# A bilinear interaction tower: which cross unit is dissolved, and when the pair matrices and layer weights are loaded

## The diff under test

- The dissolved cross unit is (5, 0) and no longer (3, 0). There are still 49 units. The second couple (groups 2 and 3) has four cross units, 2 to 5, and its diagonals are units 6 and 7 and no longer 5 and 6; the third couple has one cross unit less. From unit 15 on the order is as it was.
- The turn of group 2 stands in front of unit 1 and no longer 2, that of group 4 in front of unit 8 and no longer 7.
- Unit 1's matrix products are issued before round 34 of the picking and no longer 35.
- Only the pair matrices of units 0 to 11 are loaded at the start. Those of units 12 to 48 (37 units of 64 KB), the last two blocks of the first layer's weights and the second layer's weights (512 KB each) are issued behind the copies of the second couple; the latter two stood before these copies.
- The second layer's weights have a semaphore of their own, which is waited for in front of the second layer; every even diagonal's product waits for group 5 as well.

```diff
--- before.py
+++ after.py
@@ -20,7 +20,7 @@
 G = P // DIM
 GROUPS = FIELDS // G
 COUPLES = GROUPS // 2
-SPLIT = (3, 0)
+SPLIT = (5, 0)
 UNITS = GROUPS * GROUPS // 2 - 1
 PER_BLOCK = DIM // G
 BLOCKS = -(-UNITS // PER_BLOCK)
@@ -121,6 +121,8 @@
 
 
 HEAD_AFTER = 2
+REST_AFTER = 4
+MATS_EARLY = 4
 W1_EARLY = 5
 
 
@@ -136,7 +138,7 @@
 BY_SCALAR = {14: 0, 33: 1}
 ONES_RING = 2
 
-EARLY_UNIT = {31: 0, 35: 1}
+EARLY_UNIT = {31: 0, 34: 1}
 PIECE_RING = 2
 HOT_BANK = [(0, 1), (2, 3), (4, 5), (6, 7)]
 
@@ -160,7 +162,7 @@
 
 AFTER = {
     "l1": list(range(5, UNITS)),
-    "turn": [2, 7, 17, 23, 31, 39],
+    "turn": [1, 8, 17, 23, 31, 39],
 }
 
 
@@ -298,6 +300,7 @@
         w1_in = sem("w1_in")
         w1_rest_in = sem("w1_rest_in")
         head_in = sem("head_in")
+        w2_in = sem("w2_in")
         gathered = [sem(f"gathered{g}") for g in range(GATHERS)]
         mats_in = [sem(f"mats_in{c}") for c in range(len(MAT_CHUNKS))]
         plane_done = [sem(f"plane_done{o}") for o in range(HOTS)]
@@ -365,7 +368,7 @@
             load_tables(2)
             load_hot_ids(3)
             load_tables(3)
-            for c in range(len(MAT_CHUNKS)):
+            for c in range(MATS_EARLY):
                 load_mats(c)
             sp.dma_start(b1_sb[:], b1).then_inc(head_in, 16)
             sp.dma_start(b2_sb[:], b2).then_inc(head_in, 16)
@@ -374,9 +377,12 @@
             for g in range(GROUPS):
                 if g == HEAD_AFTER:
                     sp.dma_start(w1_sb[:, 0:W1_EARLY, :], w1[:, 0:W1_EARLY, :]).then_inc(w1_in, 16)
+                if g == REST_AFTER:
+                    for c in range(MATS_EARLY, len(MAT_CHUNKS)):
+                        load_mats(c)
                     sp.wait_ge(hot_used, len(ROUND))
                     sp.dma_start(w1_sb[:, W1_EARLY:, :], w1[:, W1_EARLY:, :]).then_inc(w1_rest_in, 16)
-                    sp.dma_start(w2_sb[:], w2).then_inc(head_in, 16)
+                    sp.dma_start(w2_sb[:], w2).then_inc(w2_in, 16)
                 if g >= 2 * MIX_RING:
 
                     sp.wait_ge(prod_done, 2 * UNIT.index((g - 2 * MIX_RING, g - 2 * MIX_RING)) + 2)
@@ -443,7 +449,7 @@
                     act.wait_ge(part_done, k // 2 + 1)
                     if b == 0:
                         if m == 0:
-                            act.wait_ge(head_in, 16 * 4)
+                            act.wait_ge(head_in, 16 * 3)
                         nc.scalar.activation(h1[:, m, :], t_ps[:], ACT.Identity, bias=b1_sb[:, m:m + 1]).then_inc(t_out, 1)
                     else:
                         if m == 0 and part_free[b]:
@@ -492,6 +498,8 @@
                 if u == t:
                     dve.wait_ge(mixed[t], 16 * len(mix_pieces(t)))
                     x_there(dve, t ^ 1)
+                    if t % 2 == 0 and t > 0:
+                        x_there(dve, SPLIT[0])
                     pairs = [sorted(partner(t, u, s) for s in (2 * half, 2 * half + 1)) for half in range(2)]
                     partners = [xt[:, low:high + 1:high - low, :] for low, high in pairs]
                 else:
@@ -628,6 +636,7 @@
                 pe.wait_ge(prod_done, LATE_READ[m])
                 by_columns(y_ps[:, LATE_BANK[m], :], w1_sb[:, BLOCKS - 1, m * P:(m + 1) * P],
                            z_t[:, BLOCKS - 1, :], m not in LATE_PARTS, True).then_inc(l1_done, 1)
+            pe.wait_ge(w2_in, 16)
             for m in range(M1):
                 pe.wait_ge(l1_out, m + 1)
                 for c in range(M2):
```

## The program it belongs to

```python
e = jnp.stack([tbl_0[ids[:, 0]], ..., tbl_39[ids[:, 39]]], axis=1)   # (512, 40, 32)
xi = e[:, iidx, :]           # iidx, jidx = triu_indices(40, k=1)
xj = e[:, jidx, :]
z = einsum('bpd,pde,bpe->bp', xi, bilinear_matrices, xj)             # (512, 780)
h = concatenate([z, dense_ctx], axis=1)
h = maximum(h @ W_top1 + b_top1, 0.0)    # 796 -> 512
h = maximum(h @ W_top2 + b_top2, 0.0)    # 512 -> 256
y = h @ W_top3                           # 256 -> 1
```

## Baseline

| what | value |
|---|---|
| time, median of 3 runs (lowest, highest) | 176.49 us (175.66, 176.54) |
| the profiled execution, its span | 176.31 us, 174.5 us |
| TensorE busy, its granted clock | 168.0 us (96% of the span), 1.0 |
| VectorE busy | 145.4 us (83%) |
| products of the units on VectorE (L505) | 98 of 1.219 us |
| idle of VectorE before L505, put down to the copies `xt<-xt` | 3.8 us in 3 waits, longest 1.8 us |
| first five blocks of the first layer's weights, 1280 KB | 6.6 us from issue to landing |
| last two blocks of them, 512 KB | 4.1 us from issue to landing |
| gathers on GpSimd (L336) | 96 issues, the last one starts at 123.71 us, 2.3 us to landing |
| the six turns (L488) | 0.70 us each, 34.6 us to 132.0 us |

### One profiled run, no edit

One profiled execution on the slowest core, in us unless ns is written; L12 is line 12 of the kernel. 1 busy time (PEld: TensorE's weight loads), 2 busy tenths in 40 slices (PEclk: granted clock), 3 DMA queues, 4 the chain that ended last, 5 costly groups with the idle time before them and its releaser, 6 DMA issues.

```text
span 174.5 us, 4015 instructions
## 1 busy us (share of the span) xinstructions
PE 168.0 (96%) x1710; PEld 53.5 (31%) x1710; DVE 145.4 (83%) x144; ACT 43.6 (25%) x58; POOL 115.1 (66%) x119
## 2 busy tenths in 40 slices
PE   6899999999899999999999999999999999999993
PEld 2234444332232323233223232332323323232220
DVE  1799998896699999899999899999999999993600
ACT  2489993220011210012110021112001121100503
POOL 3777777777777777777777777777899982122000
PEclk9999999999999999999999999999999999999999
DMA  5999987997414711010105640001000660000000
GB/s 144 370 422 398 418 244 212 318 325 215 148 43 122 229 24 18 12 15 15 15 11 128 175 105 15 15 11 19 11 2 19 165 180 4 2 0 4 0 0 0
DMA packets 12698, 19.95 MB, mean 114 GB/s; under 512 B 3828, under 2 KB 6776, under 8 KB 12552
## 3 DMA queue, kind: packets, MB, share of 16 engines
q1 hardware_dynamic: 9144, 18.03, 31.0%
q0 software_dynamic: 3072, 1.58, 5.5%
q10 hardware_dynamic: 464, 0.09, 0.3%
HBM read 11.82 MB, written 0.00 MB: 68 GB/s over the span
## 4 chain that ended last, share of the span: by engine, by line
PE 88%; DVE 4%; ACT 3%; DMA 2%; issue 1%; SPq 0%; DVEq 0%
PE y_ps L551 33%; PE z_ps L622 26%; PE t_ps L522 10%; PE y_ps L565 8%; PE y_ps L522 7%; DVE prod L505 3%; PE t_ps L565 2%; DMA hot_id<-hot_ids 2%; PE z_ps L565 1%; DVE hot L482 1%; ACT plane L408 1%; ACT xt L427 0%; ACT hot_id L465 0%; ACT xt L428 0%; PE t_ps L643 0%
## 5 line engine op out<-in xcount | busy, mean ns | idle before, releaser
L505 DVE TENSOR_TENSOR prod<-y_ps,xt 128x1024 f32<-128x1024 f32 x98 | 114.8, 1219 | 10.8 <-DMA xt<-xt 3.8
L336 POOL DMA_INDIRECT x_rows<-rows,row x96 | 92.1, 959 | 29.2 <-issue 29.0
L551 PE MATMUL y_ps<-xt,m_sb 32*128 32x512 f32 x392 | 61.6, 640 | 0.5 <-issue 0.5
L622 PE MATMUL z_ps<-prod,sel 128*32 128x512 f32 x392 | 52.2, 604 | 0.6 <-issue 0.4
L522 PE MATMUL t_ps<-z_t,table 128*32 128x256 f32 x352 | 27.1, 379 | 0.0
L482 DVE TENSOR_SCALAR hot<-hot_id,number 128x2048 bf16<-128x2048 int16 x34 | 22.9, 751 | 4.1 <-DMA hot_id<-hot_ids 4.1
L551 PEld LDWEIGHTS y_ps<-xt,m_sb 32*128 32x128 f32 x392 | 18.4, 182 | 24.7 <-DVE prod L505 13.7
L522 PEld LDWEIGHTS t_ps<-z_t,table 128*32 128x32 f32 x352 | 11.4, 110 | 26.4 <-issue 26.4
L622 PEld LDWEIGHTS z_ps<-prod,sel 128*32 128x32 f32 x392 | 7.8, 107 | 37.4 <-DVE prod L505 20.1
L565 PE MATMUL y_ps<-hot,plane 128*32 128x512 bf16 x200 | 15.1, 379 | 0.2 <-ACT plane L408 0.2
L344 POOL TENSOR_TENSOR hot_id<-x_rows,hot_id 128x512 f32<-128x512 f32 x6 | 7.6, 1274 | 11.6 <-ACT x_rows L451 11.6
(11 more groups left out here) (39 smaller groups left out, 62.2 us busy)
## 6 DMA issues: line engine op xcount, KB each, us to landing
xt<-xt SPq DMA_DIRECT2D x18, 192.0 KB, 2.5
xt<-xt SPq DMA_DIRECT2D x17, 128.0 KB, 2.4
hot_id<-hot_ids SPq DMA_DIRECT2D x4, 512.0 KB, 6.0
xt<-xt SPq DMA_DIRECT2D x32, 64.0 KB, 2.0
x_rows<-rows,row POOLq DMA_INDIRECT x96, 2.3
table<-hot_tables SPq DMA_DIRECT2D x2, 640.0 KB, 8.4
table<-w SPq DMA_DIRECT2D x1, 1280.0 KB, 6.6
table<-hot_tables SPq DMA_DIRECT2D x2, 512.0 KB, 5.2
```

The lines of the kernel that those rows point to most:

```text
L336: pool.indirect_dma_start(out=x_rows[:, g, c, :], out_offset=None, in_=rows, in_offset=bass.IndirectOffsetOnAxis(ap=row[:, n:n + 1], axis= ...
L505: nc.vector.tensor_tensor(prod[:, k % PROD_UNITS, 2 * half:2 * half + 2, :], y_ps[:, 2 * slot:2 * slot + 2, :], partners[half], ALU.mult). ...
L551: last = nc.tensor.matmul(y_ps[:, 2 * slot + place(t, u, s) % 2, :], m_sb[rows, k, :], xt[rows, moving(t, u, s), :], start=True, stop=True)
L622: last = nc.tensor.matmul(z_ps[s * DIM:(s + 1) * DIM, :], window, prod[:, k % PROD_UNITS, place(*UNIT[k], s), :], start=first, stop=(k == ...
```

## Forecast, written ahead of the run

TensorE was taken to set the pace from unit 6, VectorE before. Waits of 3.0 us plus up to 0.70 us for the hidden turn made 3.7 us at most, say 3.4 us: 173.1 us, between 172.3 and 174.9.

## Timing with the edit

Run time went down by 1.1%.

| | kernel before | kernel after |
|---|---|---|
| time, median of 7 runs (lowest, highest) | 176.49 us (175.66, 177.31) | 174.54 us (174.02, 175.20) |
| ratio to the kernel before, 95% interval | | 0.9894 [0.9863, 0.9926] |
| profiled execution, span | 174.5 us | 172.2 us |

The kernel is 1.95 us faster by the medians; the two profiled executions are 2.3 us apart. The forecast was 173.1 us, between 172.3 and 174.9: the direction and the range held, the range with 0.36 us to spare, and the gain was 0.57 of the 3.4 us forecast.

The account below looks back on a forecast made before the run.

Parts of the forecast that it names:

- Both waits for the copies go: In front of the second couple's two diagonals: VectorE's waits of 1.79 and 1.23 us for copies both vanish.
- They are worth 3.0 us: VectorE's two waits in front of the second couple's diagonals: removing them gains 1.79 + 1.23 = 3.0 us.
- TensorE sets the pace there: From unit 6 on, TensorE's 2.50 us for each unit bounds, against 2.36 us on VectorE; before that VectorE does.
- The hidden turn gives up to 0.7 us more: The turn moves into VectorE's 0.80 us wait for unit 1's products, giving back up to 0.70 us.
- The gathers of the later turns are landed 1 us before they are wanted, the tightest in front of unit 23: Later turns: their gathers land 1 us or so before the turns want them, tightest before unit 23.
- The copies would land at 41 and 45 us, because the turn comes sooner and only one load stands ahead of them: Second couple's copies: landed at about 41 and 45 us, before the diagonals want them at about 44 and 46 us.
- The way to the other side: the matrices share the DMA engines with the copies, which then land 6 us later: Behind the second couple's copies: 2.4 MB of matrices delay them some 6 us, time about 178 us; slower given 0.04.

## Review

### Why the prediction was right in direction and too large in size

The main cause of the gain: two waits are gone. In front of the two diagonal units of the second couple VectorE had waited 1.79 and 1.23 us for partner rows copied within SBUF. In the kernel after they are there in time, and the way from unit 2 to the last copy of the sums takes 121.22 us and not 123.53 us. The whole change took 0.9894 [0.9863, 0.9926] of the time before, 1.95 us less. One more cross unit (2.36 us of VectorE) in front of the diagonals is enough for that: with the other dissolved unit alone, the loads and the turn of group 2 as before, the kernel took 0.9883 [0.9835, 0.9931]. The loads moved alone gave 0.9963 [0.9934, 0.9991], the turn alone 1.0009 [0.9963, 1.0055].

Whether the cross unit is needed as well is open. Moved together, the loads and the turn let SyncE begin the copies at 31.93 us, and no longer at 35.37 us, and in a second profile of the kernel after they were landed by 40.0 us for the first diagonal and 43.6 us for the second. Without the cross unit VectorE would have wanted them at 42.30 and 44.66 us, an estimate from its starts and waits in the kernel before, so these two moves alone might have removed the waits as well. No run has them without the cross unit.

Point by point:

- **Both waits for the copies go.** Right. From unit 2 to unit 9 none of the kernel after's waits is for a copy.
- **They are worth 3.0 us.** Too large; it was the mis-sized term. With the two waits taken out of the kernel before by themselves, the way from unit 2 to the last copy of the sums shrank by 2.36 us, not 3.02 us, and the time to 0.9905 [0.9871, 0.9939], 1.7 us less. While VectorE waited, TensorE had gone on with sums (1.00 us) and pieces of the first layer (0.43 us each). Without the waits VectorE comes to TensorE sooner than that work is done and waits for it: 0.52 us in the kernel after, 0.76 us with the waits taken out. The prediction said itself that TensorE sets the pace there (2.50 us for each unit against 2.36 us on VectorE), and then summed idle time of the other engine.
- **The hidden turn gives up to 0.7 us more.** Wrong: unit 2 began 0 us sooner in one profile of the kernel after, 0.14 us in the other, and 0.26 us with the turn moved alone, whose time did not measurably change. The step that failed was to take VectorE's next work as ready. Unit 2's matrix products stand behind the last round of the picking on TensorE, and VectorE waited 0.38 and 0.96 us for them in the two profiles of the kernel after. With the waits for the first couple's copies taken out as well, unit 1 started at 31.74 us and unit 2 still not before 35.09 us.
- **The gathers of the later turns are landed 1 us before they are wanted, the tightest in front of unit 23.** Wrong in part. The 3.5 MB of matrices and weights that the change sends at 41.5 to 46 us run beside the last gathers of group 4, and the turn in front of unit 8 waited 0.80 us for one in a second profile of the kernel after, and 1.45 us in the kernel after with no copies read by its first four diagonals. In the first profile of the kernel after it did not wait. The prediction went by when gathers are issued, and took the 2.3 us to landing as fixed. With the matrices at the start the wait was gone in both profiles. What it costs on average is not settled: that version took 0.9835 and 0.9879 of the time before, the kernel after 0.9894 and 0.9899, with intervals of about 0.004 on either side.
- **The copies would land at 41 and 45 us, because the turn comes sooner and only one load stands ahead of them.** Right, by 1 us or more to the safe side: in a second profile of the kernel after the last recorded landing of the first diagonal's is at 40.0 us and of the second's at 43.6 us, against starts of the diagonals at 45.11 and 47.59 us. It takes both moves. With only the loads moved, the copies still began at 35.43 us behind the turn, and VectorE waited 0.9 and 3.5 us (0.86 and 2.48 us with the matrices at the start): 14 copies take 9.6 us to issue, and the last one is used 3.6 us after its issue begins. With six copies in place of 14 in the kernel before, the weights still ahead, the waits were 2.25 and 0 us.
- **The way to the other side: the matrices share the DMA engines with the copies, which then land 6 us later.** It did not come. With the loads moved alone the second wait was 3.46 us with the matrices behind the copies and 2.48 us without, but the first of these executions ran at a granted clock of 0.99, so even this 1 us is not shown. The small gathers felt the matrices instead.

The sum: the profiles show 2.36 us for the waits and nothing for the turn, against 2.31 us seen and 3.7 us added up. Both mistakes made the forecast too large, and neither hid the other. The median gain of 1.95 us is 0.36 us less than that between the profiles. Late gathers in some executions would explain it (the second profile of the kernel after, with the wait of 0.80 us, has a span 0.6 us longer), but that is not shown: the cross unit alone and the removed waits alone, without matrices beside the gathers, gained 2.1 us and 1.7 us by their ratios, so the difference is within the scatter.

The Trainium skill's page "DMA: Bandwidth & Descriptors", section "Queues, rings and completion order", says that each DMA engine takes turns between its queues, one packet at a time. By that rule a small gather does not queue behind 3.5 MB of another queue but is slowed by it, and this case's traces agree: 2.3 us at the median, 6.7 us beside the matrices, landed at 50.7 us and so before the last of the matrices issued with it (52.0 us).

### What to carry to other kernels

Idle time of one engine is worth only what the other engine's backlog leaves of it: here 3.0 us of waiting on VectorE was worth 2.4 us, because TensorE had used part of it. Count a removed wait on the engine that sets the pace afterwards. Putting independent work in front of a consumer (one more cross unit) was worth the whole gain by itself, while moving the loads or the turn alone was worth little, since each left the other in front of the copies. When two things hold a transfer, moving one shows nothing of what both would give. And a large load moved to a "free" place must be checked against every small transfer in flight there, as the landing times of an uncrowded stretch do not hold in it.

### What the runs showed of the hardware that was not expected

- Small transfers got late beside large ones: a gather of 6.7 us (median 2.3 us) beside the matrices, and four 8 KB transfers of the dense inputs of 6.4 us, beside copies within SBUF and weights of the layers. The latter varied from one execution to the next: TensorE waited 2.04 us for them in one profile of a kernel and not at all in another of the same kernel.
- Copies within SBUF of 64 to 192 KB cost SyncE 0.64 to 0.70 us each to issue, so that 14 of them take longer to issue (9.6 us) than the 7.3 us, an estimate, that their 1.57 MB would take at the 215 GB/s or so that the DMA engines moved while they ran (214 GB/s from 41 to 43 us of the kernel before).
